# Windowed attention: the order of exponential and maxima copy on ACT, and of the product in POOL's beat

## The edit

On ACT the copy of the maxima of pair s+1 comes ahead of the exponential of pair s. On POOL the product of pair s becomes the first operation of the beat, ahead of the reciprocal deviations of pair s-2 and the addition of the norm's bias for pair s+3. On TensorE the turned scores get one more wait, for the exponential of the pair before.

```diff
                 def _(gp):
                     def beat(s):
+                        if s.real():
+                            met(gp, pr_ok, s)
+                            p = pT[:, s.odd]
+                            e = rpbx[:].rearrange("p (j g) n -> p j (g n)", j=4).unsqueeze(2).to_broadcast([P, 4, 2, 2 * N])
+                            gp.tensor_tensor(p, p, e, ALU.mult).then_inc(pe_ok.sem, 1)
                         q = s - 2
...
                             gp.tensor_tensor(x1[:, q.p, :], xw[:, q.p, :], be1[:], ALU.add).then_inc(xb_ok.sem, 1)
-                        if s.real():
-                            met(gp, pr_ok, s)
-                            p = pT[:, s.odd]
-                            e = rpbx[:].rearrange("p (j g) n -> p j (g n)", j=4).unsqueeze(2).to_broadcast([P, 4, 2, 2 * N])
-                            gp.tensor_tensor(p, p, e, ALU.mult).then_inc(pe_ok.sem, 1)
...
-                        if s.real():
-                            met(ac, t_ps, s)
-                            met(ac, o_ps, s - 2)
-                            ac.activation(pT[:, s.odd].rearrange("p j w n -> p j (w n)"), turned, ACT.Exp).then_inc(pr_ok.sem, 1)
                         q = s + 1
                         if q.real():
                             met(ac, mT_ps, q)
                             met(ac, t_ps, q - 2)
                             ac.activation(mT[:, q.odd, :], maxima, ACT.Copy).then_inc(mT_ok.sem, 1)
+                        if s.real():
+                            met(ac, t_ps, s)
+                            met(ac, o_ps, s - 2)
+                            ac.activation(pT[:, s.odd].rearrange("p j w n -> p j (w n)"), turned, ACT.Exp).then_inc(pr_ok.sem, 1)
                         value_rows(s + 6)
...
                     def turned_scores(q):
 
                         met(pe, mx_ok, q + 1)
+                        met(pe, pr_ok, q - 1)
                         met(pe, mT_ok, q)
```

## The program it belongs to

```python
shifted = jnp.roll(x, (-SS, -SS), axis=(1, 2))          # SS = 4
win = shifted.reshape(B, H_ // WS, WS, W_ // WS, WS, C).transpose(0, 1, 3, 2, 4, 5).reshape(-1, N, C)
qkv = (win @ qkv_w.T + qkv_bias).reshape(-1, N, 3, NH, hd).transpose(2, 0, 3, 1, 4)
q, k, v = (qkv[0], qkv[1], qkv[2])
attn = jnp.einsum('bhnd,bhmd->bhnm', _l2n(q), _l2n(k)) * scale
attn = attn + rpb[None]                                 # one bias for each head and pair of positions
attn = attn.reshape(-1, nW, NH, N, N) + ATTN_MASK[None, :, None]
attn = jax.nn.softmax(attn.reshape(-1, NH, N, N), axis=-1)
out = jnp.einsum('bhnm,bhmd->bhnd', attn, v).transpose(0, 2, 1, 3).reshape(-1, N, C)
out = out @ proj_w.T + proj_b
...
x = x + _ln(out, norm1_g, norm1_b)
```

## The kernel as it stood

| | |
|---|---|
| median of 3 runs | 3379.63 us |
| profiled execution | 3377.55 us, span 3375.7 us |
| attention (the loop of beats) | from about 80 to about 940 us of the span |
| TensorE busy, whole span | 2947.7 us (87%) |
| VectorE / ACT / POOL busy | 2425.7 / 1575.2 / 1394.6 us |
| mean granted TensorE clock | 0.885 of full speed |
| granted clock in 140:340, 340:540, 540:740, 740:940 us | 0.81, 0.75, 0.76, 0.82 |

### One profiled run, no edit

How to read it: one execution, slowest core, us unless ns; L and a number is a source line. 1 busy time by engine, 2 the same in 40 slices (tenths; PEclk the granted TensorE clock), 3 DMA queues, 4 the chain that set the end, 5 groups by cost and what they waited for, 6 DMA issues and landing times. The chain is left out here.

```text
span 3375.7 us, 93554 instructions
## 1 busy us (share of the span) xinstructions
PE 2947.7 (87%) x35559; PEld 2204.0 (65%) x35559; DVE 2425.7 (72%) x6254; ACT 1575.2 (47%) x3047; POOL 1394.6 (41%) x1616
## 2 busy tenths in 40 slices
PE   2889899898889969999898888888882999999999
PEld 1666666666657747777787666666661666667776
DVE  2686777868735558888687777877772777768888
ACT  1554555555434423333100433333330677778887
POOL 0476666657733311111001356665665000017776
PEclk9796877769779979999899888887885999999999
DMA  3000000000012210000000011111112344433333
GB/s 100 16 24 21 23 23 22 23 20 25 17 52 73 73 35 20 24 22 13 3 4 19 26 46 51 51 44 44 50 42 69 88 96 97 97 90 100 98 98 93
DMA packets 293307, 162.71 MB, mean 48 GB/s; under 512 B 93180, under 2 KB 284040, under 8 KB 292616
## 3 DMA queue, kind: packets, MB, share of 16 engines
q1 hardware_dynamic: 276488, 123.14, 13.3%
q0 software_dynamic: 16384, 33.59, 3.2%
HBM read 66.74 MB, written 71.30 MB: 41 GB/s over the span
## 5 line engine op out<-in xcount | busy, mean ns | idle before, releaser
L2303 DVE TENSOR_TENSOR e_glo<-e_g,e_ghi 128x512 f16<-128x512 f32 x540 | 375.2, 695 | 170.6 <-ACT e_ghi L2210 162.3
L2189 POOL DMA_INDIRECT e_got<-ys_dram,e_idx x256 | 254.5, 994 | 508.5 <-DMA ys_dram<-e_yo 421.6
L2205 ACT ACTIVATE e_g<-psum,b 128x512 f32<-128x512 f32 x540 | 371.2, 687 | 180.6 <-PE psum L2359 163.9
L2376 PE MATMUL psum<-w2hi,e_ghi 128*128 (+1 forms) x2160 | 394.9, 219 | 9.0 <-DVE e_glo L2303 6.8
L2380 PE MATMUL psum<-w2hi,e_glo 128*128 (+1 forms) x2160 | 390.3, 219 | 0.0
L2378 PE MATMUL psum<-w2lo,e_ghi 128*128 (+1 forms) x2160 | 390.2, 219 | 0.0
L1739 POOL DMA_INDIRECT xs_dram<-m_xt,m_idxl x256 | 268.2, 1048 | 111.8 <-issue 72.0
L503 POOL TENSOR_TENSOR pT<-pT,rpbx 128x1024 f32<-128x1024 f32 x128 | 301.4, 2355 | 28.4 <-ACT pT L569 28.4
L2376 PEld LDWEIGHTS psum<-w2hi,e_ghi 128*128 128x128 f16 x2160 | 210.8, 98 | 117.0 <-issue 46.2
L699 PE MATMUL psum<-vd,pT 128*64 128x18 f32 x4096 | 180.7, 235 | 67.6 <-ACT mT L574 67.6
L2378 PEld LDWEIGHTS psum<-w2lo,e_ghi 128*128 128x128 f16 x2160 | 211.3, 98 | 38.3 <-issue 0.3
(11 more groups left out here) (332 smaller groups left out, 7761.1 us busy)
## 6 DMA issues: line engine op xcount, KB each, us to landing
ys_dram<-e_yo SPq DMA_DIRECT2D x71, 256.0 KB
f_xm<-x_dram SPq DMA_DIRECT2D x32, 256.0 KB
mid_dram<-f_xm SPq DMA_DIRECT2D x32, 256.0 KB
l_t<-mid_dram SPq DMA_DIRECT2D x16, 512.0 KB
m_t<-mid_dram SPq DMA_DIRECT2D x16, 512.0 KB
res_dram<-m_rest SPq DMA_DIRECT2D x16, 512.0 KB
e_acc<-res_dram SPq DMA_DIRECT2D x32, 256.0 KB
out_dram<-e_acc SPq DMA_DIRECT2D x32, 256.0 KB, 2.2
```

The costliest lines, as they stand in the source:

```text
L2189: gp.indirect_dma_start(out=got[:, q % 2, k, t, :], out_offset=None, in_=ys, in_offset=bass.IndirectOffsetOnAxis(idx[:, q // 2, i:i + 1], 0))\
L2205: ac.activation(g32[:, c % 4, :], bank(c % 4), ACT.Gelu, bias=bias, scale=1.0 / WSCALE)\
L2303: ve.tensor_tensor(glo[:, c % 4, :], g32[:, c % 4, :], ghi[:, c % 4, :], ALU.subtract)\
L2376: pe.matmul(o, ghi[:, c % 4, g], w2hi[:, e, f, :], start=first and t == 0, stop=False, skip_group_check=True)
```

## Timing with the edit

The kernel now needs 6.3% less time.

The changed kernel takes 3166.87 us (median of 10 runs, 3159.45 to 3172.66) beside 3377.42 us of the kernel before (10 runs): ratio 0.9368, 95% interval 0.934 to 0.9395. The profiled execution took 3169.01 us, span 3167.2 us; the mean granted clock of TensorE is 0.928 instead of 0.885.

What follows compares the result with a forecast made beforehand. The prediction took TensorE's work, with waits that depend on its clock, to bound the attention; about 83 full-clock beats at 0.75 us each gave 62 us off about 3380 us, hence 3316 us, range 3262 to 3354.

Steps and rivals of the forecast that it cites:

- the copy of the maxima ahead of the exponential removes TensorE's largest wait: In front of the sums (L699): projection and copy run side by side, nearly all of 67.6 us in 103 waits goes.
- VectorE is relieved because POOL's product no longer lies on its L622: In the attention beat: the product starts right after the exponential, relieving VectorE by about 1 us a beat.
- The danger that the prediction named on the other side: Product holds VectorE's L642 or the heads' normalisation: maxima 1.5 us late in half the beats; 3400 us with lower clock.
- a beat at full clock becomes 0.75 us shorter: Attention beats at full clock: 0.53 us for the copy, a little more at full clock, and 0.15 us from earlier maxima.
- The term for the maxima: TensorE's wait for the maxima: these come a little earlier, worth 0.15 us a beat.
- about 83 beats run at full clock and the slow ones give little: Of the attention's 128 beats, about 83 run at full clock and gain 0.75 us each, 62 us; slow ones little.
- the granted clock could go either way with a busier TensorE: TensorE's clock: a busier engine may change it either way; this set the width of the range, 3262 to 3354 us.

## Afterwards

### Why the prediction was too cautious

The forecast was 3316 us (3262 to 3354); the kernel took 3166.87. The cause of the result is that TensorE hardly waits any more, and this pays twice. Between the first and the last product of the attention loop the time fell from 835.8 to 631.2 us, 204.6 of the 208.5 us of the span. Some 85 us of that come from TensorE's clock and some 119 us from a shorter beat at the same clock. With the gap in front of the sums filled by useless matmuls (the filler) and nothing else changed, the kernel before ran its loop in 750.5 us, with a granted clock of 1.00 instead of 0.77, and the whole in 3292.5 us. From there to the changed kernel, at 1.00 as well but for its last beats, are 750.5 - 631.2 = 119.3 us. The split is for this order of steps; the parts are not independent.

**That the copy of the maxima ahead of the exponential removes TensorE's largest wait: right.** It was 67.6 us in 103 times and is 11.0 us, none longer than 0.2 us.

**That VectorE is relieved because POOL's product no longer lies on its L622: right.** L622 took 1.90 us while the product ran and takes 0.21 us now (median 1389 ns before, 216 after). With the product moved alone it was 227 ns in the mean already. With the swap on ACT alone it was 1741 ns, TensorE waited for the maxima and for the product instead, and the kernel took 3329 us beside 3390. The Trainium skill, "SBUF — State Buffer", "Who interferes with whom", has the rule: a VectorE instruction with two inputs in SBUF contends with a GpSimd one that reads SBUF. The traces agree, and they agree too in what is not held: L642 and L596, with one input in PSUM, keep 351 and 291 ns though the product now runs beside them. The danger that the prediction named on the other side (3400 us, by the product holding these two) did not come. POOL and VectorE meet in a new place, at little cost: L629 has a median of 851 ns instead of 692, and POOL's multiplication L509 a mean of 588 ns instead of 403.

**That a beat at full clock becomes 0.75 us shorter: right in kind, small in size.** Two beats went from 11.69 to 9.84 us, so it was 0.92 us a beat. The forecast added 0.53 us for the copy (67.6 us over all 128 beats), "a little more", and 0.15 us for earlier maxima. But the waits lie in the beats at full clock: in two of these TensorE waited 0.82 and 0.37 us for the copy and 0.73 us for the maxima, so 0.60 and 0.37 us a beat. The term for the maxima was the one that was too small. What is left is one wait of about 0.19 us in two beats. VectorE had been busy 37.51 of 40 us at full clock and is now at 35.5 with a fifth more beats.

**That about 83 beats run at full clock and the slow ones give little: this is the step that failed.** It took the share of time at 1.2 GHz as given. It was an effect of the waits. At full clock the 127 beats from the first to the last product would have taken 127 x 5.845 = 742 us; they took 836, so up to 94 us were lost to the low clock, and the useless matmuls won back 85. The prediction saw TensorE busy 38.62 of 40 us in a slow stretch and concluded that there was nothing to gain in it; but a stretch is slow because of what came ahead of it, and at 1.2 GHz the engine looks busy because its work takes longer. The 127 beats at 0.92 us (117 us) and these 85 to 94 us make 202 to 211 us; the measured difference of the loop is 204.6, where the forecast had 62.

**That the granted clock could go either way with a busier TensorE: wrong as an evenly open question.** The runs with the least idle time have 1.00. With the orders on ACT and POOL left as changed, a wait put back in front of the sums took it from 0.97 to 0.61; with the gap in front of the sums filled, the kernel before went from 0.77 to 1.00:

| kernel | clock, 140 to 740 us | loop, us | total, us |
|---|---|---|---|
| before | 0.77 | 835.8 | 3377 |
| swap on ACT alone | 0.81 | 793.3 | 3329 |
| product first alone | 0.67 | 890.4 | 3428 |
| changed, with a wait for the exponential put back | 0.61 | 956.2 | 3503 |
| before, gap filled with useless matmuls | 1.00 | 750.5 | 3293 |
| product first alone, gap filled | 1.00 | 714.0 | 3255 |
| changed, with the same filler | 1.00 | 690.0 | 3230 |
| changed | 0.97 | 631.2 | 3167 |

(The changed kernel's 0.97 is 1.00 up to about 708 us and 0.50 in the last beats, behind waits of 0.80, 0.98 and 0.65 us within 5 us.) That load lowers the clock is ruled out here: the filler is load, and with it the clock rose. The Trainium skill, "TensorE: Matmul & The Clock Gate", Part 1, describes a gate that lets TensorE run at 2.4 GHz while it has been busy and at 1.2 GHz otherwise. By that rule the filler should hold the clock, and it does. The waits that were enough here are no longer than 1.1 us each.

**Neither part of the change is worth much alone.** The swap alone gave 1.6%. The product alone cost 1.4%: it freed VectorE, but the wait for the copy was left, up to 1.1 us long, and the clock was 0.67. With that wait filled the same kernel took 3255 us, 173 us less. The third edit, TensorE's added wait for the exponential, was not run by itself; the scores of the same beat already wait for the same exponential.

What stays open: which idle times make the clock fall and which do not. Waits of up to 0.8 us for the maxima, in half of the beats, left it at 1.00 when the other gap was filled. The product alone (mean clock 0.67) and the kernel before (0.77) waited the same part of their time at full clock, 32 of 198 us and 52 of 322 us; with the wait put back it was 23 of 117 us (0.61), with the swap alone 42 of 363 us (0.81). So more waiting at full clock went with a lower clock, but the first two show that the amount does not settle it. No run here separates the length of a gap from how often it comes, nor the gap itself from the work that TensorE does in a stretch of time: the useless matmuls close the one and add to the other.

### What to carry to other kernels

Where the granted clock alternates between two levels in a stage, look for TensorE's short waits in front of the falls, and price a wait as its own length and the slow time that it brings. Count the waits over the time at full clock, where they lie, and not over the whole stage. Here the slow time was about two fifths of the gain. A slow stretch in which TensorE looks full is not evidence that nothing can be gained there. A cheap test is to fill the wait with useless matmuls into a free bank: if the kernel gets faster by doing more and its granted clock rises, the clock is the cause. And when two waits hold one engine, try both cures together before either is given up: one alone may even measure slower.

### What the runs showed of the hardware

- Waits of at most 1.1 us, in a loop in which TensorE was busy 90 to 94% of the time, went with a granted clock of 0.61 to 0.81 in the mean; in one of these kernels 640 useless matmuls in the gap in front of the sums held it at 1.00 and made the kernel 2.6% faster.
- The sum of the waits does not tell the clock. 39.1 us of waits in 600 us went with 0.67 and 57.1 us with 0.77, because TensorE waits little while it is slow (4 us in 267 us at 1.2 GHz in the kernel before, 8 in 384 with the product alone); of the time at full clock both waited 0.16.
- A VectorE instruction of 0.21 us on 64 columns takes up to 1.90 us when it meets a multiplication of 2.35 us on POOL; an instruction with one input in SBUF and a constant (L615) goes from 0.20 to up to 1.16 us. A reduction from SBUF (L612, 0.68 us) and instructions that read one operand from PSUM (L602, L642, L596) are not delayed.
